# Fewer GpSimd clears between the indirect gathers of a graph network

**Trace summary.** One profiled execution on the slowest core, in us unless ns is written; L12 is line 12 of the kernel. 1 busy time (PEld: TensorE's weight loads), 2 busy tenths in 40 slices (PEclk: granted clock), 3 DMA queues, 4 the chain that ended last, 5 costly groups with the idle time before them and its releaser, 6 DMA issues. The chain is left out here.

```text
span 11169.7 us, 142489 instructions
## 1 busy us (share of the span) xinstructions
PE 6670.2 (60%) x32436; PEld 5455.0 (49%) x32436; DVE 8019.0 (72%) x33105; ACT 5906.2 (53%) x13869; POOL 8339.6 (75%) x7782
## 2 busy tenths in 40 slices
PE   6026666666775566677746666784456665654444
PEld 3026655655554566667746666673234443432222
DVE  8348899955555999989988888454557776864444
ACT  0025567766665999979857887232124332332222
POOL 7746678878886888766637776776877787878887
PEclk8569988877777555578868888555557655655555
DMA  4977778832222777634424554453335433432221
GB/s 127 303 258 261 264 268 289 290 129 66 67 66 68 233 234 236 217 120 143 141 85 165 177 177 158 136 152 93 85 109 161 124 108 92 130 100 60 60 59 56
DMA packets 1019502, 1694.49 MB, mean 152 GB/s; under 512 B 304877, under 2 KB 535080, under 8 KB 1018594
## 3 DMA queue, kind: packets, MB, share of 16 engines
q1 hardware_dynamic: 782752, 1361.06, 36.4%
q0 software_dynamic: 175936, 218.82, 8.1%
q10 hardware_dynamic: 59970, 105.49, 2.8%
HBM read 988.03 MB, written 707.78 MB: 152 GB/s over the span
## 5 line engine op out<-in xcount | busy, mean ns | idle before, releaser
L1351 POOL DMA_INDIRECT g_got<-scaled,row_src x2352 | 2230.0, 948 | 817.5 <-issue 625.9
L903 DVE SCALAR_TENSOR_TENSOR g_sums<-g_got,first,g_sums 128x128 f32<-128x128 f32 (+3 forms) x3136 | 882.9, 282 | 1186.0 <-DMA g_got<-scaled,row_src 1042.6
L299 PE MATMUL g_a_p_z<-sb_L_gnn_W,g_a_u_t 128*128 128x128 f32 (+3 forms) x2574 | 651.3, 397 | 795.2 <-issue 287.7
L299 PEld LDWEIGHTS g_a_p_z<-sb_L_gnn_W,g_a_u_t 128*128 128x128 f32 (+1 forms) x2574 | 483.8, 266 | 969.3 <-issue 661.3
L1186 ACT COPY g_a_u_t<-g_a_p_t 128x512 f32<-128x512 f32 (+3 forms) x495 | 224.9, 454 | 1311.8 <-issue 558.8
L299 PE MATMUL g_bb_p_z<-sb_L_gnn_W,g_bb_u_t 128*128 128x128 f32 (+2 forms) x4302 | 830.0, 360 | 100.1 <-DVE g_bb_z L1078 77.3
L907 DVE SCALAR_TENSOR_TENSOR g_sums<-g_sums,cont,g_got 128x128 f32<-128x128 f32 (+3 forms) x3128 | 881.1, 282 | 1.6 <-DVE g_sums L903 1.1
L299 PEld LDWEIGHTS g_bb_p_z<-sb_L_gnn_W,g_bb_u_t 128*128 128x128 f32 x4302 | 746.3, 259 | 153.6 <-issue 129.5
L1186 ACT COPY g_bb_u_t<-g_bb_p_t 128x1024 f32<-128x1024 f32 (+2 forms) x294 | 233.6, 795 | 1007.6 <-PE g_bb_p_t L290 628.1
L1342 POOL MEMSET g_idle<- 128x1024 f32 x785 | 762.0, 971 | 0.3
L1351 POOL DMA_INDIRECT g_got<-xs,idx_src x392 | 370.6, 945 | 320.9 <-DVE g_a_own L1022 116.8
(11 more groups left out here) (497 smaller groups left out, 24472.7 us busy)
## 6 DMA issues: line engine op xcount, KB each, us to landing
raw<-gb_u SPq DMA_DIRECT2D x98, 768.0 KB
xs<-f_o ACTq DMA_DIRECT2D x97, 516.0 KB
f_x<-in_x ACTq DMA_DIRECT2D x97, 512.0 KB
g_bb_own<-in_x SPq DMA_DIRECT2D x97, 512.0 KB
wide<-g_bb_o SPq DMA_DIRECT2D x97, 512.0 KB
g_bb_own<-wide SPq DMA_DIRECT2D x97, 512.0 KB
g_bb_res<-in_x SPq DMA_DIRECT2D x97, 512.0 KB
x<-g_bb_o SPq DMA_DIRECT2D x97, 512.0 KB
```

Of the source, the lines that this page charges most:

```text
L299: last = nc.tensor.matmul(dst_psum[0:p, q * g * width:(q * g + n) * width], turned_tile[0:n * k, q * P:q * P + p], weight[0:n * k, 0:n * w ...
L903: nc.vector.scalar_tensor_tensor(out=self.firsts, in0=new, scalar=first[:, col], in1=self.firsts, op0=ALU.mult, op1=ALU.add).then_inc(run_ ...
L1351: pool.indirect_dma_start(got[b.s4][:, c * row:(c + 1) * row], None, table, bass.IndirectOffsetOnAxis(ap=index[:, b.n * CH + c:b.n * CH + ...
```

**Old kernel.**

| what | us |
|---|---|
| time, median of 3 (lowest, highest) | 11152.59 (11139.19, 11163.82) |
| the profiled execution: its time, its span | 11171.49, 11169.7 |
| GpSimd busy | 8339.6 (75%) |
| VectorE busy | 8019.0 (72%) |
| TensorE busy (matmul) | 6670.2 (60%) |
| ScalarE busy | 5906.2 (53%) |
| 785 clears of L1342 (g1, g3 to g8) | 762.0, mean 0.971 |
| 196 clears of L1513 (gated edges) | 190.2, mean 0.970 |
| 2352 gathers of g3 to g8, issue on GpSimd | 2230.0, mean 0.948 |
| 784 gathers of the gated edges, issue on GpSimd | 823.2, means 1.013 and 1.087 |
| 396 scatters of g8, issue on GpSimd | 394.4, mean 0.996 |

**Reference program.**

```python
# every GCN layer (two in block 0, six in block 3)
h = h @ W
msg = h[row] * norm[:, None]
agg = segment_sum(msg, col, num_segments=n)
h = relu(agg + b)
# block 1, the gated edges
z = concatenate([x[dst], x[src], edge_attr], axis=-1)
msg = sigmoid(z @ Wf.T + bf) * softplus(z @ Ws.T + bs)
agg = segment_sum(msg, dst, num_segments=n)
```

**Change tried.** GpSimd clears `idle` behind every other block of gathers in g1 and g3 to g7 (even blocks return before the clear). In g8 the clear behind the gathers is gone and the one behind the scatters stays, so there is one a step. In the gated edges there is no clear. g2 and all other work are as before.

```diff
                         def rest(b):
 
+                            if not scatters and b.n % 2 == 0:
+                                return
                             if rests.k:
                                 pool.wait_ge(pool_step, rests.k)
                             nc.gpsimd.memset(idle[:, :], 0.0).then_inc(pool_step, 1)
...
                         if scatters:
-                            pipeline(pool, [(gather, 0, NBE), (rest, 0, NBE), (na.scatter, 4, NBA), (rest, 4, NBA)])
+                            pipeline(pool, [(gather, 0, NBE), (na.scatter, 4, NBA), (rest, 4, NBA)])
                             na.scatters_done()
...
-                idle = sb("idle", [P, REST])
...
                                     ).then_inc(ready[b.s4], DMA)
-                                if rests.k:
-                                    pool.wait_ge(pool_step, rests.k)
-                                nc.gpsimd.memset(idle[:, :], 0.0).then_inc(pool_step, 1)
-                                rests.count()
-
-                        rests = Steps(pool_step, 999)
                         pipeline(pool, [(gather, 0, NBE)])
```

**Forecast.** GpSimd's instruction stream was taken as the bound in most touched passes. Gains of 145 (gated edges), 140 (g4 to g7), 80 (last pass), 15 (g3) and 5 us (g1) sum to 385: 11152 to 10767, rounded to 10770 us, range 10680 to 10960.

**Outcome.** The kernel now needs 1.0% more time.

The changed kernel takes 11268.25 us (median of 10 runs, 11236.93 to 11320.56), the kernel before 11158.21 us in the same number of runs (11139.19 to 11182.03): a ratio of 1.0101, 95% interval 1.0084 to 1.0118. It is 110 us slower, where about 380 us faster was forecast.

What follows compares the result with a forecast made beforehand.

Steps and rivals of the forecast that it cites:

- The bound and the price of a clear: In most passes touched, GpSimd's own instruction stream is the bound, and a clear costs 0.83 us of its cadence.
- the faster cadence could be kept: Gated edges, g4 to g7 and last pass: removed clears shorten GpSimd's stream, with something taken off where other engines come near.
- -80 were forecast: Last pass, g8: 98 clears removed, 81 us of stream, of which the pass gives its whole 80 us.
- -140 were forecast: g4 to g7: 49 clears removed in each, 163 us, taken as 140 because VectorE comes near in g5 and g7.
- The gated edges: Gated-edge pass: 196 clears removed, 163 us if the stream stays the bound, taken as 145 us.
- 10.8 for TensorE's chain with ScalarE: Gated edges: TensorE, busy 851 of 1210 us, and its chain with ScalarE leave little beneath 10.8 us a block.
- g3 and g1: Gathers in g3 already wait for VectorE's sums, g1 is held by rows without edges: gains of 15 and 5 us.
- The way to the other side: Without clears, gather issues stretch: 0.25 us on some 3,500 issues adds 875 us against 407, ending near 11,500 us.
- slower for any reason: Whole kernel: the chance of a slower result was 0.06, against 0.90 for faster and 0.04 for the same.

**Why the prediction was wrong.**

g1 to g8 are the graph passes in their order; g8, the last, also writes its rows with indirect DMAs (scatters), eight indirect DMAs a step in all.

- **The bound and the price of a clear: right.** The forecast took GpSimd's instruction stream as the bound of most of these passes, and a clear as 0.83 us of its cadence. Measured: blocks of 5.0 us without a clear and 5.83 with one, g8's steps 11.1 against 11.9 us.
- **The step that failed: that the faster cadence could be kept.** The sum multiplied 0.83 us by the clears removed, and took a little off where another engine was near. But from about 1.39 us per indirect DMA in g8 (1.49 before), completion signals (semaphore increments) reach their waiters later and later: in g8 ScalarE started 0.04 us behind TensorE's transposes in all 99 steps before, and over 1 us behind in 36 of 99 after, up to 14.4 us. The engines behind TensorE run empty, and GpSimd goes on until its next gather or scatter needs their work, and then stops. In g8 that gave back all: 81 us saved in 98 steps, 17 stops of 84 us together in front of scatters, and a net change of -2 us where -80 were forecast. In g4 to g7 it gave back more than all: +116 us where -140 were forecast.
- **The main cause** of the 1.0% loss is thus the mean pace of GpSimd's indirect DMAs in the graph passes. With only the gated clears removed the kernel took 0.9945 of before. With half a clear behind every block (the mean pace of the change, evenly spread) it took 1.0100, the same as the change's 1.0101. With the change's clears doubled in length (the mean pace of before, in the change's runs of eight) it took 0.9991, and with no clear 1.0247. The 0.5% between 0.9991 and 0.9945 is left open; it lies mostly in g3 and g8.
- **The gated edges: right in direction, half the size.** -145 us forecast, -68 measured. The eight issues would need 10.0 us a block and the forecast allowed 10.8 for TensorE's chain with ScalarE, a term that no row shows; it runs at 11.6, with the same late signals (55 of 98 blocks over 1 us, up to 32.5 us, none before).
- **g3 and g1: wrong in sign.** There GpSimd already waited for VectorE, so the clears looked free to drop: -15 and -5 us forecast, +56 and +22 measured. TensorE's signals came late there before the change too, and in g3 the longest delay grew from 3.8 to 19.4 us, in g1 from 5.3 to 7.6. GpSimd's slack didn't protect; that it issues faster between its waits is the likely reason.
- **The way to the other side was named, with the wrong mechanism.** The forecast said that the clears may give the DMA or a port shared with VectorE time to recover, and priced it as longer issues, +0.25 us each. Issues did not change (0.948 and 0.947 us in g3 to g8). What was late was the completion signals of TensorE, and of VectorE to itself; slower for any reason was given 6 in 100. (The passes hold 3,924 gathers and scatters, not some 3,500, so that sum would be 981 us and not 875.)
- **Not bytes.** With 32 of 128 rows a gather in g3 to g8 and no clear, the passes were no shorter (one run; g4 633 us against 609 with all rows) and signals as late (35 of 99 in g8, up to 18.6 us).

**What to carry to other kernels.**

When an engine does idle work in front of indirect DMAs, look for what it paces before counting it as cost. The sign is a waiter that starts microseconds behind the end of its producer, often released by "remote", while GpSimd issues indirect DMAs back to back. Here the trace of the kernel before had it in g1, g3, g5, g6 and g7 (up to 5.6 us), though not in g8, g4 or the gated edges. Then keep the mean pace of issues below the point where signals fall behind: in g8 1.49 us each was enough and 1.39 was not. The point isn't sharp, nor the same in every pass: in g7 at an even 1.46 us 18 of 99 copies came late, without cost to the rhythm. Useful work on GpSimd between the issues might serve as well as the clear; no run tried it. A tighter run-ahead limit was no substitute (1.0210 of before, against 1.0247 without it).

**What the runs showed of the hardware.**

- Completion signals of TensorE came up to 14 us late in g8 and 32.5 us in the gated edges while GpSimd issued indirect DMAs every 1.25 to 1.4 us, and VectorE's signals to itself up to 1.8 us late. In the excerpt of g8 they caught up in pauses: the two waiters of 10215.56 went during a clear, those of 10234.56 2.4 us after GpSimd had come to rest. In the kernel before TensorE's signals were late too in some passes: in g1 a semaphore rose 4.8 us behind the end of its transposes (915.86 to 920.63).
- The lateness builds up over blocks. In g7 GpSimd ran at 5.0 and 5.8 us a block for nine blocks and then stood for 10.5 us; in g8 the cycle was about eight steps, with no clear about four.
- It depends in the main on the mean pace of the issues: at g8's 1.39 us 36 of 99 steps were late in groups of eight and 43 in groups of four, at 1.49 us one and none. Fewer rows didn't help: 128 rows take 0.947 us to issue and 32 rows 0.864 us, with 35 of 99 late.
- A kernel can take longer the less one engine has to do: 785, 393 and 0 clears of 1024 columns in the graph passes gave, with none in the gated edges, 0.9945, 1.0101 and 1.0247.
- Open: what path is overloaded (the semaphore updates of the DMA engines, GpSimd's own writes, or something else), why TensorE suffers most, whether a rest without a clear would do, and why g3 lost time even at the mean pace of before with doubled clears (709 against 663 us; the longest delay there was 7.8 us against 5.6). No run here separates these.
